# Cross-attention steps in groups of four, and an earlier first stage, in a Perceiver block with a mixture of experts

**Profiler page.** How to read it: one execution, slowest core, us unless ns; L and a number is a source line. 1 busy time by engine, 2 the same in 40 slices (tenths; PEclk the granted TensorE clock), 3 DMA queues, 4 the chain that set the end, 5 groups by cost and what they waited for, 6 DMA issues and landing times.

```text
span 580.5 us, 11634 instructions
## 1 busy us (share of the span) xinstructions
PE 555.8 (96%) x4750; PEld 476.3 (82%) x4750; DVE 355.3 (61%) x519; ACT 265.2 (46%) x461; POOL 85.8 (15%) x91
## 2 busy tenths in 40 slices
PE   3998999999999999999999999899699999999997
PEld 3998876899966999966999866686498999999996
DVE  5545766356675456675547675566756776766743
ACT  3214566223476124575124665286345454455521
POOL 4300560100741000832000002113000000000000
PEclk9999999999999999999999999999999999999999
DMA  7769923188813298722096795040244466455201
GB/s 291 222 200 211 232 76 102 38 203 220 222 52 106 73 221 192 204 73 71 18 244 140 195 371 220 2 145 1 73 146 147 143 218 216 152 212 190 99 0 37
DMA packets 34665, 86.77 MB, mean 149 GB/s; under 512 B 5389, under 2 KB 12557, under 8 KB 30360
## 3 DMA queue, kind: packets, MB, share of 16 engines
q1 hardware_dynamic: 25338, 66.25, 38.8%
q10 hardware_dynamic: 9280, 19.86, 11.2%
HBM read 59.33 MB, written 1.59 MB: 105 GB/s over the span
## 4 chain that ended last, share of the span: by engine, by line
PE 85%; DVE 6%; DMA 3%; ACT 3%; issue 2%; ACTq 1%; SPq 0%; DVEq 0%
PE TP L567 31%; PE TP L686 12%; PE O L567 10%; PE S L567 9%; PE O L701 8%; PE S L660 4%; PE TP L573 3%; PE S L573 2%; DVE nmx L1185 2%; ACT c_hi L950 1%; DVE c_lo L1148 1%; PE S L820 1%; PE O L573 1%; DMA craw<-ctxT 1%; DMA wraw<-xwT 1%
## 5 line engine op out<-in xcount | busy, mean ns | idle before, releaser
L1185 DVE TENSOR_REDUCE nmx<-S 128x1 f32<-128x1024 f32 x64 | 78.0, 1219 | 18.2 <-PE S L660 18.2
L993 ACT ACTIVATE prob<-S,nmx 128x1024 f32<-128x1024 f32 x64 | 71.6, 1119 | 38.1 <-DVE nmx L1185 37.6
L567 PE MATMUL TP<-c_hi,w_hi 128*128 128x256 f32 x256 | 75.3, 294 | 12.1 <-DVE c_lo L1148 12.1
L686 PE MATMUL TP<-ident,prob 128*128 128x128 f32 x512 | 80.6, 284 | 0.0
L567 PE MATMUL TP<-c_hi,w_lo 128*128 128x256 f32 x256 | 73.4, 287 | 0.0
L567 PE MATMUL TP<-c_lo,w_hi 128*128 128x256 f32 x256 | 73.4, 287 | 0.0
L686 PEld LDWEIGHTS TP<-ident,prob 128*128 128x128 f32 x512 | 54.6, 140 | 21.7 <-issue 17.5
L1229 DVE COPY pt<-TP 128x512 f32<-128x512 f32 x64 | 44.0, 688 | 41.8 <-PE TP L686 41.8
L1295 DVE TENSOR_TENSOR e_lo<-eraw,e_hi 128x2048 fp32r<-128x2048 f32 x27 | 61.7, 2285 | 3.8 <-ACT e_hi L1046 3.7
L567 PE MATMUL TP<-x_hi,e_hi 128*128 128x256 f32 x216 | 61.7, 286 | 1.4 <-DVE x_lo L1337 1.4
L567 PEld LDWEIGHTS TP<-c_hi,w_hi 128*128 128x128 f32 x256 | 49.9, 195 | 14.8 <-issue 10.3
(11 more groups left out here) (172 smaller groups left out, 1176.5 us busy)
## 6 DMA issues: line engine op xcount, KB each, us to landing
eraw<-w SPq DMA_DIRECT2D x27, 1024.0 KB, 4.8
kst<-pt SPq DMA_DIRECT2D x192, 128.0 KB, 3.3
craw<-ctxT ACTq DMA_DIRECT2D x29, 512.0 KB, 4.5
wraw<-xwT ACTq DMA_DIRECT2D x8, 512.0 KB, 5.3
craw<-ctxT SPq DMA_DIRECT2D x3, 512.0 KB, 8.4
qst<-q_parts SPq DMA_DIRECT2D x18, 64.0 KB
prob<-xwT SPq DMA_DIRECT2D x1, 1024.0 KB, 9.3
q_parts<-prob SPq DMA_DIRECT2D x2, 512.0 KB, 3.1
```

The costliest lines, as they stand in the source:

```text
L567: mm = nc.tensor.matmul(out_ap, l, r, start=(ic == 0 and n == 0), stop=(ic == IC - 1 and n == 2))
L686: mm = nc.tensor.transpose(TP[:, g % TB, (2 * k + hl) * P:(2 * k + hl + 1) * P], home(2 * p + hl)[:, keys], ident[:, :])
L993: nc.scalar.activation(home(h), S[:, 2 * (u % 2):2 * (u % 2) + 2, :].rearrange("p n k -> p (n k)"), ACT.Exp, bias=nmx[one], accum_out=den[ ...
L1185: nc.vector.tensor_reduce(nmx[:, h // HPC, half, h % HPC:h % HPC + 1], S[:, 2 * (u % 2):2 * (u % 2) + 2, :].rearrange("p n k -> p (n k)"), ...
```

**Starting point.**

| what | us |
|---|---|
| time, median of 3 | 582.39 |
| the profiled execution's own time | 582.29 |
| its span | 580.5 |
| PE busy, of the span | 555.8 (96%) |
| DVE busy, ACT busy | 355.3 (61%), 265.2 (46%) |
| PE idle before the projections (L567), released by c_lo, in all | 12.1 |
| PE idle before the scores (L660), released by the mask row's load | 1.4 |
| maximum of a unit on DVE (L1185), exponential on ACT (L993), mean | 1.219, 1.119 |
| copy of a transposed bank on DVE (L1229), on ACT (L979), mean | 0.688, 0.585 |
| first matmul of stages 1 to 4 | 9.74, 106.89, 191.65, 276.35 |
| distance of matmuls of 256 columns from 9.74 to 15.64, and after it | 0.21, 0.12 |
| second layer norm row of the queries done on DVE; its transposes start on PE | 16.81; 18.18 |

**Computes.**

```python
x = x + xattn(layernorm(x), ctx, mask)   # 16 heads of 32, 128 queries on 2048 keys, batch 2
x = x + attn(layernorm(x))               # causal self-attention over 128 tokens
x = x + ffn(layernorm(x))                # 8 experts, top 2, and a shared one: silu(x w1) * (x w3) @ w2

def xattn(x, memory, mask):
    q = split(x @ wq.T + bq) / np.sqrt(32)
    k = split(memory @ wk.T + bk)
    v = split(memory @ wv.T + bv)
    logit = where(mask, -inf, einsum('bhqd,bhkd->bhqk', q, k))
    return merge(einsum('bhqk,bhkd->bhqd', softmax(logit), v)) @ wo.T + bo
```

**Modification.** The steps are ordered by block: four transposes, the scores that fall between them, then the four products of the block before. The third and fourth transposes of a stage are moved ahead of the last value projection, whose banks change places for that. In the first stage weights and context of the first chunk are split in quarters of their own, the first projection waits quarter by quarter, 11 matmuls whose results are not used stand ahead of it, the mask's load goes to the SyncE queue ahead of the stacked keys, and the semaphore of the stacked queries is split in two.

```diff
--- before.py
+++ after.py
@@ -62,17 +62,18 @@
 GROUPS = STAGE_STEPS // GSTEPS
 
 
-SCORES_AT = {3: 8, 6: 9, 8: 10, 11: 11, 13: 12, 16: 13, 18: 14, 21: 15}
-EXP_AT = {5: 8, 8: 9, 10: 10, 13: 11, 15: 12, 18: 13, 20: 14, 23: 15}
-
-FACTORS_AT = {22: (0,), 25: (1, 2, 3), 27: (4, 5, 6, 7, 8)}
+
+SCORES_AT = {4: 8, 6: 9, 9: 10, 11: 11, 13: 12, 15: 13, 17: 14, 19: 15}
+EXP_AT = {4: 7, 6: 8, 8: 9, 11: 10, 13: 11, 15: 12, 17: 13, 19: 14, 21: 15}
+
+FACTORS_AT = {21: (0,), 24: (1, 2, 3), 26: (4, 5, 6, 7, 8)}
 
 LOAD_C_AT = {8: 3, 14: 4, 20: 5}
-LAG = 3
 TB = 3
 PTS = 2 * HPC
 PB = 8
 KROWS = 3 * HD + 1
+WARM = 11
 
 E = 8
 NE = E + 1
@@ -238,7 +239,12 @@
 
         k_stacked = [[sem(f"k_stacked_{g}_{n}") for n in range(2)] for g in range(HPC)]
         v_mm, v_out = sem("v_mm"), sem("v_out")
-        q_stacked = sem("q_stacked")
+
+        q_stacked = [sem(f"q_stacked_{o}") for o in range(OC)]
+        mask_stacked = sem("mask_stacked")
+
+
+        first_c, first_w, first_rest = sem("first_c"), sem("first_w"), sem("first_rest")
 
         s_mm, nmx_made, exp_done = sem("s_mm"), sem("nmx_made"), sem("exp_done")
         t_mm, pv_mm, o_out = sem("t_mm"), sem("pv_mm"), sem("o_out")
@@ -268,7 +274,7 @@
         out_stored = sem("out_stored")
 
         KST = 3 * 16
-        QST = (3 * OC + 1) * 16
+        QST = 3 * 16
         QSTORED = 2 * 16
 
 
@@ -288,20 +294,18 @@
                        ("V", 1), ("fold", s - 1)]
             out += [("K", 3), ("V", 2), ("K", 4), ("V", 3), ("S", 0), ("E", 0), ("K", 5), ("S", 1), ("E", 1),
                     ("V", 4), ("S", 2), ("E", 2), ("K", 6), ("S", 3), ("E", 3), ("K", 7), ("S", 4), ("E", 4), ("W", 0),
-                    ("V", 5), ("C", 0), ("S", 5), ("E", 5), ("V", 6), ("C", 1), ("A", 0), ("A", 1), ("S", 6), ("V", 7),
-                    ("W", 1), ("C", 2), ("E", 6), ("S", 7), ("O", 0), ("O", 1)]
-            for g in range(2, STAGE_STEPS):
-
-                at_end = (g - LAG) % GSTEPS == GSTEPS - 1
-                products = [("O", g - LAG)] if g - LAG > 1 else []
-                out += products * at_end + [("A", g)]
-                for what, at in (("S", SCORES_AT), ("E", {**EXP_AT, 3: 7})):
+                    ("V", 5), ("C", 0), ("S", 5), ("E", 5), ("V", 6), ("C", 1), ("A", 0), ("A", 1), ("S", 6),
+                    ("A", 2), ("A", 3), ("V", 7), ("W", 1), ("C", 2), ("E", 6), ("S", 7)]
+            for g in range(BSTEPS, STAGE_STEPS):
+                out += [("A", g)]
+                for what, at in (("S", SCORES_AT), ("E", EXP_AT)):
                     out += [(what, at[g])] if g in at else []
                 out += [("F", n) for n in FACTORS_AT.get(g, ())]
                 if s + 1 < STAGES and g in LOAD_C_AT:
                     out += [("load", LOAD_C_AT[g])]
-                out += products * (not at_end)
-            out += [("O", g) for g in range(STAGE_STEPS - LAG, STAGE_STEPS)]
+                if g % BSTEPS == BSTEPS - 1:
+                    out += [("O", n) for n in range(g - 2 * BSTEPS + 1, g - BSTEPS + 1)]
+            out += [("O", g) for g in range(STAGE_STEPS - BSTEPS, STAGE_STEPS)]
             return out + (ends if s + 1 == STAGES else [])
 
         def slot(s, c):
@@ -310,7 +314,7 @@
 
         def act_splits(s, c):
 
-            return c + 1 if s == 0 else NCH + (s - 1) * (NCH - CS) + c + 1 - CS
+            return c if s == 0 else NCH - 1 + (s - 1) * (NCH - CS) + c + 1 - CS
 
         def unit(u):
 
@@ -351,12 +355,14 @@
                 for n, part in enumerate((0, 0, 1)):
                     eng.dma_start(f32(qst[n * HD:(n + 1) * HD, o, :, :]),
                                   q_dram[part, :, half * OC + o, b * T:(b + 1) * T].rearrange(
-                                      "(g r) t -> r g t", g=HPC)).then_inc(q_stacked, 16)
+                                      "(g r) t -> r g t", g=HPC)).then_inc(q_stacked[o], 16)
+
+        def load_mask(eng, b):
             eng.dma_start(f32(kst[3 * HD:KROWS, :, :, :]).rearrange("p o g k -> p (o g) k"),
-                          mask_dram[b:b + 1, :].unsqueeze(1).to_broadcast([1, HS, S2])).then_inc(q_stacked, 16)
+                          mask_dram[b:b + 1, :].unsqueeze(1).to_broadcast([1, HS, S2])).then_inc(mask_stacked, 16)
 
         def v_bank(n):
-            return TP[:, 2, :] if n % 2 else O[:, :]
+            return O[:, :] if n % 2 else TP[:, 2, :]
 
         def oproj_bank(b):
 
@@ -387,6 +393,8 @@
                 sp.dma_start(craw[:, 2], ctxT[0, 2]).then_inc(craw_in[2], 16)
                 sp.wait_ge(mask_made, 5)
                 sp.dma_start(mask_dram, f32(mask_r)).then_inc(mask_stored, 16)
+                sp.wait_ge(mask_stored, 16)
+                load_mask(sp, 0)
 
             def stack_keys(s, n):
 
@@ -408,6 +416,8 @@
                 if s > 0:
                     sp.wait_ge(s_mm, UNITS * s)
                     load_queries(sp, s)
+                    if s % 2 == 0:
+                        load_mask(sp, s // 2)
                 for what, n in order(s):
                     if what == "K" and n % 2:
                         stack_keys(s, n)
@@ -608,16 +618,26 @@
                 mm.then_inc(q_mm, 1)
 
             def project_k(s, c):
-                if c == 0:
+                def quarter_ready(ic):
+                    if ic < IC - 1:
+                        pe.wait_ge(first_rest, 2 * (ic + 1))
+                    else:
+                        pe.wait_ge(w_made, 1)
+                        wait_chunk(pe, 0, 0)
+
+                first_one = s == 0 and c == 0
+                if c == 0 and not first_one:
                     pe.wait_ge(w_made, 2 * s + 1)
-                wait_chunk(pe, s, c)
+                if not first_one:
+                    wait_chunk(pe, s, c)
                 if c >= 2:
                     pe.wait_ge(k_out, s * NCH + c - 1)
                 for o in range(OC):
                     cols = slice(o * P, (o + 1) * P)
                     mm = products(TP[:, c % 2, o * CK:(o + 1) * CK],
                                   lambda ic: (w_hi[:, 0, ic, cols], w_lo[:, 0, ic, cols]),
-                                  lambda ic: (c_hi[:, slot(s, c), ic, :], c_lo[:, slot(s, c), ic, :]))
+                                  lambda ic: (c_hi[:, slot(s, c), ic, :], c_lo[:, slot(s, c), ic, :]),
+                                  *([quarter_ready] if first_one and o == 0 else []))
                 mm.then_inc(k_mm, 1)
 
             def project_v(s, c):
@@ -626,8 +646,8 @@
                     pe.wait_ge(v_out, s * NCH + c - 1)
                 if c == 0:
                     pe.wait_ge(w_made, 2 * s + 2)
-                    if s > 0:
-                        pe.wait_ge(o_out, s * GROUPS)
+                if c == 1 and s > 0:
+                    pe.wait_ge(o_out, s * GROUPS)
                 for k in range(CK // P):
                     keys = slice(k * P, (k + 1) * P)
                     mm = products(bank[:, k * HW:(k + 1) * HW],
@@ -638,12 +658,15 @@
             def scores(s, u):
                 h, half = unit(u)
                 if u == 0:
-                    pe.wait_ge(q_stacked, QST * (s + 1))
+                    pe.wait_ge(q_stacked[0], QST * (s + 1))
+                    pe.wait_ge(mask_stacked, 16 * (s // 2 + 1))
                     if s == 0:
                         pe.wait_ge(ones_made, 1)
                         pe.wait_ge(xT_out, B)
                     else:
                         pe.wait_ge(o_normed, s)
+                if u == HPC:
+                    pe.wait_ge(q_stacked[1], QST * (s + 1))
                 if u == 1:
                     if s == 0:
                         pe.wait_ge(q_made, 2)
@@ -679,7 +702,7 @@
                 elif g < 2:
                     pe.wait_ge(k_out, s * NCH + NCH - 1 + g)
                 else:
-                    pe.wait_ge(v_out, (s + 1) * NCH)
+                    pe.wait_ge(v_out, (s + 1) * NCH - 1)
                 for k in range(2):
                     for hl in range(2):
                         keys = slice((2 * j + k) * P, (2 * j + k + 1) * P)
@@ -691,7 +714,7 @@
                 p, half, j = block_of(g)
                 wait_pt(pe, s, g)
                 if g == 0:
-                    pe.wait_ge(v_out, (s + 1) * NCH - 1)
+                    pe.wait_ge(v_out, (s + 1) * NCH)
                 elif g % GSTEPS == 0:
                     pe.wait_ge(o_out, s * GROUPS + g // GSTEPS)
                 for k in range(2):
@@ -732,6 +755,11 @@
                         transpose_queries()
                     elif what == "q":
                         project_q(n)
+
+
+            pe.wait_ge(consts, 3)
+            for n in range(WARM):
+                nc.tensor.matmul(S[:, 3, 0:P], ident[:, :], ident[:, :], start=True, stop=True)
 
             for s in range(STAGES):
                 stage(s)
@@ -938,9 +966,9 @@
                 act.wait_ge(ln_mv, B * n + b + 1)
                 nc.scalar.activation(std[:, b:b + 1], mv[:, b, 1:2], ACT.Sqrt, bias=epsc[:, 0:1]).then_inc(ln_std, 1)
 
```

(37 more changed lines are left out.)

**Forecast.** It took TensorE, 96% busy, as the bound, its steps priced by changes between two kinds of work; 582.4 - 9 (four stages) - 2.5 (start) gave 571.0 us, range 565.0 to 578.0.

**Outcome.** New time over old: 0.9708, so faster.

The changed kernel takes 565.41 us (median of 4 runs, 564.16 to 566.71) against 582.38 us, a ratio of 0.9708 with a 95% interval of 0.9684 to 0.9732: 17.0 us less. The span of the profiled execution went from 580.5 to 563.8 us.

What follows compares the result with a forecast made beforehand.

Steps and rivals of the forecast that it cites:

- The price of the change of work: TensorE's steps in a stage: four grouped steps cost about 2.95 us against 3.76, so seven blocks save 5.7 us a stage.
- a further step of transposes: Grouped steps on TensorE: a second step of transposes adds 1.04 - 0.66 = 0.38 us.
- a further product: Grouped steps on TensorE: each further product adds (1.28 - 0.43) / 3 = 0.28 us.
- The 1.1 us a stage taken back: Steps of a stage: eight scores already part many pairs, so 1.1 us is deducted, leaving 4.6 us saved a stage.
- The waits of the bursts: Grouped blocks: waits for copies and exponentials cost 2.3 us a stage, so four stages give 4 x 2.3 = 9 us.
- The fourth transpose's wait for the copy of the first: Three banks, four transposes: the copy ends about 1.3 us into the block, where TensorE would be there after 1.2.
- The first stage, 2.5 us: Kernel start: earlier first projection, about 1.4 us staying, and the mask's wait of 1.4 us, taken together as 2.5 us.
- the mask's wait: First stage: the wait of 1.4 us for the mask may go too.
- The way to the other side: 28 regrouped steps each lose 0.25 us in copies, 7 us a stage against 4.6 gained: about 589 us; slower had chance 0.10.

**Why the prediction was right, and which steps of it were not.**

The main cause of the 17.0 us is that TensorE changes less often between the transposes of probabilities (weights 128x128) and the products with v (weights 128x32). Each change there and back costs about 0.28 us, and a stage has 7 of them instead of 27, which makes 5.6 us a stage; 1.9 us of that go into new waits for exponentials, and 3.7 us a stage are left. With transposes and products one by one again and all else of the change kept, the kernel took 583.71 us, as much as before (ratio 1.0007, 0.9991 to 1.0023), and a stage 85.65 us instead of 81.02. With two and two it took 568.63 us (ratio 0.9737) and a stage 81.92. With the grouping alone in the old kernel it was 568.66 us (ratio 0.9767), with the first stage's changes alone 579.76 us (ratio 0.9947).

The Trainium skill, in "TensorEngine Tiling (Array Packing)", section "Key Properties", says that changing the tiling mode, and not just the tile, drains TensorE. The trace agrees: between transposes, which use the whole array, and products, which use quarters of it 32 columns wide, the loader of weights is idle for 0.17 us, on the way back for 0.20 us, and hardly at all inside a run. That these idle times are that drain was not shown by itself; no run changed the shape of the weights and kept the order.

Point by point:

- **The price of the change of work, 5.7 us a stage: right.** The prediction priced four steps at 2.95 us grouped against 3.76 one by one; the trace shows 2.93. Twenty changes fewer at 0.28 us are 5.6 us. Two terms inside were off and cancelled: a further step of transposes costs (1.92 - 0.59) / 3 = 0.44 us, not 0.38, and a further product (1.01 - 0.36) / 3 = 0.22, not 0.28. They had been taken from differences of busy times, which hold overlapped tails; starts give the price.
- **The 1.1 us a stage taken back because scores already part the pairs: this term failed.** Two scores add 0.95 us to a block one by one (4.71 against 3.76 us) and 1.19 with four together (4.12 against 2.93), of which 0.24 is a wait for an exponential. So a block with scores has the same changes to save as one without. That the 4.6 us left after this term agree with the 85.65 - 81.02 = 4.63 us measured between one by one and four together is luck: the measured figure already has 0.96 us of waits in it.
- **The waits of the bursts, 2.3 us a stage: right in kind, mis-sized, and in part at another place.** The second score of a block does wait for an exponential, but 0.24 us and not 0.35 to 0.6, four times a stage, 0.96 us. The fourth transpose's wait for the copy of the first is not seen: blocks without scores take 2.93 us. Another 0.94 us a stage are lost where the prediction did not look, at the head of the steps, where no product stands between two scores any more and the exponential that the second waits for stands behind a value copy on ScalarE. It is there also with transposes and products one by one. Together 1.9 us. So 5.6 - 1.9 = 3.7 us a stage were left instead of 2.3, 14.7 us in four stages instead of 9.
- **The first stage, 2.5 us: the sum nearly right, its terms not, and so in part luck.** It gave about 2.2 us in the trace (2.4 with these changes alone; the same start with other step orders gave up to 3.5). The prediction had the first projection start near 7.5 us, the first values end near 15.3 and 1.4 us stay of that. The first projection did start at 8.31 instead of 9.74 us, but the transposes of the queries behind the first value projection started at 18.37 us instead of 18.18: in this trace nothing was gained there. The quarters are made until 11.25 us on VectorE, and the granted clock fell to 0.50 (1.2 GHz) at about 9.7 us, so that matmuls of 256 columns took 0.21 us again until 16.5 us; in the kernel before they had sped up at 15.64. The layer norm's rows came 0.7 us later as well (17.47 against 16.81 us in the kernel before), so a full clock could have put them at most 0.7 us ahead of the kernel before. With the same start and the step order of before these transposes started at 17.48 us, so an execution can differ by as much as is in question here. The other term, the mask's wait, was right: 1.4 us, and the first score starts at 46.29 instead of 47.68. About 0.7 us more came at the third score, which waited for an exponential until 55.32 and now starts at 53.13, 3.51 instead of 4.21 us behind the second; the prediction did not have that.
- **The way to the other side**, copies met by exponentials and maxima so that each regrouped step loses 0.25 us, did not come at that size: ScalarE held a block with two scores up by 0.24 us, and blocks without scores not at all.

The prediction of 571.0 us was 5.6 us too long, almost all of it in the four stages, 14.7 instead of 9 us: 4.4 us by the 1.1 us a stage taken back for the scores, the rest by waits charged too high. The first stage gave 0.3 us less than thought.

**What to carry to other kernels.**

When TensorE alternates between full-width matmuls and packed narrow ones, count the changes, and price one from the starts of rows, not from busy times: TensorE can look 96% busy while a tenth of its time goes into changing over (27 changes of 0.28 us are 7.6 of the 84.7 us of a stage, an estimate). Group the work as far as the PSUM banks and their copies allow, and group by two if four is too much: here pairs got 3.7 of the 4.6 us a stage, and in blocks with two scores four together were no better than pairs, as ScalarE's exponentials came too late. Look for new waits at the head of the reordered phase too, and in the order of the engines that feed it. The matmuls issued only to raise the clock showed no gain that stands clear of the noise: without them the kernel took 567.44 us (ratio 0.9728, 0.9700 to 0.9757, against 0.9708, 0.9684 to 0.9732, with them), and the real work behind them came in pieces with gaps.

**What the runs showed of the hardware that was not expected.**

- A change from transposes with 128x128 weights to products with 128x32 weights and back costs 0.27 to 0.28 us, the same for runs of one, two and four steps (3.76, 3.20 and 2.93 us for four steps), while the busy time of PE shows none of it as idle.
- The clock raised by the unused matmuls did not last: after 4.9 us of them, a gap of 1.8 us and five matmuls at the fast rate (0.12 us for 256 columns), the granted clock fell at about 9.7 us and was 0.50 from 10.2 to 15.0 us. In two other runs with the same start (pairs, and one by one) the window from 10.2 to 15.0 us shows 0.50 too. In the run with the first stage's changes alone it shows 1.00, though its matmuls take 0.21 us from the first one on, until 14.3 us. The Trainium skill, in "TensorE: Matmul & The Clock Gate", section "What's actually happening", says that the throttled state is the default and activity releases it; the 0.21 us of the first matmuls in the kernel before, at 9.74 us, agree.
- The recorded clock can't be read alone at the start of a program: the kernel before has 1.00 in its window from 9.7 to 15.6 us, where its matmuls of 256 columns take 0.21 us each, the time of 1.2 GHz. The distance of matmuls tells the rate. The time at which they speed up is not fixed either: 15.6 us there, 13.5 us in the kernel with the grouping alone, whose start is the same.
